# Gated and down stages: two products on GpSimd, the residual on VectorE, half of the rounding subtraction on ScalarE

## The diff under test

In the gated stage, inner tiles 1 and 3 take another way: ScalarE also copies the up tile, with its scale, from PSUM to `work`, and GpSimd multiplies it there with silu; the other four stay as they were. The maxima are taken in three reductions a block (tile 0; tiles 1 and 2; tiles 3 to 5) rather than six. In the down stage ScalarE subtracts the rounding constant of the first half of each block (128 x 1408) and writes bf16, VectorE subtracts and clips the other half, then clips the first; VectorE also adds the residual, in one instruction of 128 x 1024 a block, and GpSimd has no work in the stage. Besides, an all-reduce of a zero column is run on GpSimd at the start, a silu of one column is run on ScalarE ahead of the input's scaling, the input's scaling waits for the input scale alone, and the down scale is computed ahead of the output row. The diff, cut:

```diff
         pq = [carve("x", [PW], BF16) for _ in range(2)]
         o_sb = [carve("x", [BK, D], F32) for _ in range(2)]
 
+        POOLED = (1, 3)
+        OURS = (0, 2, 4, 5)
+        HALVED = PW // 2
         PIECES = 4
         PIECE = PW // PIECES
         SIN_STEPS = 2 * 6
...
 
         def rows(ap, n=NT):
             return ap.unsqueeze(1).to_broadcast([P, n, D])
+
+        def product_done(eng, s, i):
+
+            if i in POOLED:
+                after(eng, "prod_pool", 2 * s + POOLED.index(i) + 1)
+            else:
+                after(eng, "prod", 4 * s + OURS.index(i) + 1)
+
+        def three_before(s, i):
+
+            return (s, i - 3) if i >= 3 else (s - 1, i + 3)
 
         def gated_banks(i):
 
...
                         if i == 0:
                             after(pe, "xqT", s + 1)
                         gate, up = gated_banks(i)
-                        after(pe, "prod", IC * s + i - 2)
+                        before, j = three_before(s, i)
+                        if j in POOLED:
+                            after(pe, "up_out", 2 * before + POOLED.index(j) + 1)
+                            after(pe, "silu", IC * before + j + 1)
+                        else:
+                            after(pe, "prod", 4 * before + OURS.index(j) + 1)
                         for dst, wT in ((gate, wgT), (up, wuT)):
                             for half in range(2 if i == IF else 1):
                                 o = dst[0:P, 0:BT] if i < IF else dst[half * IR:(half + 1) * IR, 0:BT // 2]
...
                 s = t
                 if live(s, NB):
                     after(pe, "pq", s + PIECES)
-                    after(pe, "o_mul", 2 * s - 2)
+                    after(pe, "pq_low", s)
+                    after(pe, "o_mul", s - 1)
                     for k in range(BK):
                         half = k // (BK // 2)
                         for i in range(IC):
...
             act.wait_ge(sem("swd_mm"), 1)
             A(swd_r[:, :], bank1[3][:, 0:D], ACT.Copy).then_inc(sem("act_weights"), 1)
 
-            act.wait_ge(sem("scale_ready"), 1)
+            A(qs[:, 12:13], cols[:, 4:5], ACT.Silu)
+            act.wait_ge(sem("input_scale"), 1)
 
             def scale_input(s):
 
...
                     if live(s, NB):
                         n = BT if i < IF else BT // 2
                         after(act, "gated_mm", IC * s + i + 1)
-                        after(act, "prod", IC * s + i + 1 - SILUS)
+                        act.wait_ge(sem("scale_ready"), 1)
+                        product_done(act, *three_before(s, i))
                         A(silu[:, i % SILUS, 0:n], gated_banks(i)[0][:, 0:n], ACT.Silu, scale=gscale[:, 0, i:i + 1]
                           ).then_inc(sem("silu"), 1)
+                        if i in POOLED:
+                            A(work[:, ds(s * PW + i * BT, BT)], gated_banks(i)[1], ACT.Copy, scale=gscale[:, 1, i:i + 1]
+                              ).then_inc(sem("up_out"), 1)
                 if live(t + 1, NB):
                     scale_input(t + 1)
 
...
                           bias=cols[:, 6:7]).then_inc(sem("pr"), 1)
                 elif live(t, NB):
                     after(act, "pq_sub", t - 1 + (PIECES - 1))
+                    after(act, "pq_whole", t - 2)
                     A(pr[u], work[:, ds(t * PW, PW)], ACT.Identity, scale=qs[:, 5:6], bias=cols[:, 6:7]
                       ).then_inc(sem("pr"), 1)
+                    after(act, "pr", t + 1 + (PIECES - 1))
+                    after(act, "down2_mm", t - 1)
+                    A(pq[u][:, 0:HALVED], pr[u][:, 0:HALVED], ACT.Identity, bias=small[:, 62:63]
+                      ).then_inc(sem("pq_whole"), 1)
 
             steps(act, NB, 2, 3, down_act)
 
...
                     count += 1
             dve.wait_ge(sem("pos_hi"), 1)
             link(TT(pos_hl[:, 1], pos_tab, pos_hl[:, 0], ALU.subtract))
+            TS(small[:, 62:63], cols[:, 6:7], -1.0, None, ALU.mult)
             named(TS(small[:, 60:61], cols[:, 0:1], 1.0, None, ALU.mult), "setup_done")
 
             def split_weight(n, hl, raw):
...
             named(link_reduce, "amax_all")
             dve.wait_ge(sem("gmax"), 1)
             link(TT(qs[:, 2:3], qs[:, 1:2], small[:, SIG:SIG + 1], ALU.mult))
-            link(dve.reciprocal(qs[:, 4:5], qs[:, 2:3]))
+            named(dve.reciprocal(qs[:, 4:5], qs[:, 2:3]), "input_scale")
             link(TS(gscale[:, 0, :], swg[:, :], qs[:, 2:3], None, ALU.mult))
             named(TS(gscale[:, 1, :], swu[:, :], qs[:, 2:3], None, ALU.mult), "scale_ready")
 
-            def largest(s, i):
-
-                after(dve, "prod", IC * s + i + 1)
-                dve.tensor_reduce(pmax[:, ds(s * IC + i, 1)], work[:, ds(s * PW + i * BT, BT if i < IF else BT // 2)],
+            def largest(s, n, lo, hi):
+
+                for i in range(lo, hi):
+                    product_done(dve, s, i)
+                dve.tensor_reduce(pmax[:, ds(s * 3 + n, 1)], work[:, ds(s * PW + lo * BT, min(hi * BT, PW) - lo * BT)],
                                   AX.X, ALU.max, apply_absolute_value=True).then_inc(sem("pmax"), 1)
 
             def gated_dve(t, u):
...
                         after(dve, "xq_whole", t)
                         after(dve, "xqT_mm", t)
                         TS(xqb, x3s, QMAX, -QMAX - 1.0, ALU.min, ALU.max).then_inc(sem("xq"), 1)
-                    if live(s, NB):
+                    if live(s, NB) and i in OURS:
                         n = BT if i < IF else BT // 2
                         after(dve, "silu", IC * s + i + 1)
                         STT(out=work[:, ds(s * PW + i * BT, n)], in0=gated_banks(i)[1][:, 0:n],
                             scalar=gscale[:, 1, i:i + 1], in1=silu[:, i % SILUS, 0:n], op0=ALU.mult, op1=ALU.mult
                             ).then_inc(sem("prod"), 1)
-                    if live(s, NB) and i > 0:
-                        largest(s, i - 1)
+                    if live(s, NB) and i == 2:
+                        largest(s, 0, 0, 1)
+                    if live(s, NB) and i == 4:
+                        largest(s, 1, 1, 3)
                 if live(s, NB):
-                    largest(s, IC - 1)
+                    largest(s, 2, 3, IC)
 
             steps(dve, NB + 1, 2, 3, gated_dve)
 
-            dve.wait_ge(sem("pmax"), NB * IC)
-            named(dve.tensor_reduce(qs[:, 6:7], pmax[:, :], AX.X, ALU.max), "pmax_all")
+            dve.wait_ge(sem("pmax"), NB * 3)
+            named(dve.tensor_reduce(qs[:, 6:7], pmax[:, 0:NB * 3], AX.X, ALU.max), "pmax_all")
             dve.wait_ge(sem("gpmax"), 1)
             link(TT(qs[:, 8:9], qs[:, 7:8], small[:, SIG + 1:SIG + 2], ALU.mult))
+            named(dve.reciprocal(qs[:, 5:6], qs[:, 8:9]), "down_scale")
             dve.wait_ge(sem("act_weights"), 1)
             link(TS(orow[:, :], swd_r[:, :], qs[:, 8:9], None, ALU.mult))
-            named(dve.reciprocal(qs[:, 5:6], qs[:, 8:9]), "down_scale")
 
             def down_dve(t, u):
                 s, w = t - 1, (u + 1) % 2
...
                 elif live(t, NB):
                     after(dve, "pr", t + 1 + more)
                     after(dve, "down2_mm", t - 1)
-                    TS(pq[u], pr[u], -ROUND, QMAX, ALU.add, ALU.min).then_inc(sem("pq_sub"), 1)
+                    TS(pq[u][:, HALVED:PW], pr[u][:, HALVED:PW], -ROUND, QMAX, ALU.add, ALU.min).then_inc(sem("pq_sub"), 1)
                     after(dve, "pq_sub", t + 1 + more)
-                    TS(pq[u], pq[u], -QMAX - 1.0, None, ALU.max).then_inc(sem("pq"), 1)
+                    TS(pq[u][:, HALVED:PW], pq[u][:, HALVED:PW], -QMAX - 1.0, None, ALU.max).then_inc(sem("pq_low"), 1)
+                    after(dve, "pq_whole", t)
+                    TS(pq[u][:, 0:HALVED], pq[u][:, 0:HALVED], QMAX, -QMAX - 1.0, ALU.min, ALU.max).then_inc(sem("pq"), 1)
                 if live(s, NB):
                     after(dve, f"out_stored{w}", landed(s - 2, w, 1))
+                if live(s, NB) and not (isinstance(t, int) and t == NB):
+                    after(dve, "down2_mm", s + 1)
+                    o = o_sb[w].rearrange("p k d -> p (k d)")
+                    TT(o_sb[w], bank2[w][:, :].rearrange("p (k d) -> p k d", k=BK), rows(orow[:, :], BK), ALU.mult
+                       ).then_inc(sem("o_mul"), 1)
+                    after(dve, "o_mul", s + 1)
+                    TT(o, o, h_all[:, ds(s * (BK * D), BK * D)], ALU.add).then_inc(sem("out_ready"), 1)
                 for half in range(2):
-                    if live(s, NB):
+                    if isinstance(t, int) and t == NB:
                         if half == 0:
                             after(dve, "down2_mm", s + 1)
                         o = o_sb[w][:, 2 * half:2 * half + 2, :]
                         TT(o, bank2[w][:, 512 * half:512 * half + 512].rearrange("p (k d) -> p k d", k=2),
                            rows(orow[:, :]), ALU.mult).then_inc(sem("o_mul"), 1)
-                        if isinstance(t, int) and t == NB:
```

(35 more changed lines are left out.)

## The computation

```python
def _act_fake_quant(x, clip_factor):
    scale = jax.nn.sigmoid(clip_factor) * jnp.max(jnp.abs(x)) / QMAX
    return jnp.clip(_ste_round(x / scale), -QMAX - 1.0, QMAX) * scale
...
xq = _act_fake_quant(x, clip_x[0])
gate = jnp.einsum('bsh,ih->bsi', xq, _weight_fake_quant(w_gate))
up = jnp.einsum('bsh,ih->bsi', xq, _weight_fake_quant(w_up))
h = _act_fake_quant(jax.nn.silu(gate) * up, clip_down[0])
return jnp.einsum('bsi,hi->bsh', h, _weight_fake_quant(w_down))
...
h = h + _L0_ffn_ref(_layernorm(h, axis=-1), ...)
```

## Where the time went without the edit

| what | value |
|---|---|
| median of 3 runs | 637.34 us (637.16 to 637.78) |
| profiled execution, its own time | 637.83 us |
| its span in the profile | 636.0 us |
| busy: PE / DVE / ACT / POOL | 491.2 / 503.2 / 368.4 / 297.4 us |
| mean granted TensorE clock | 0.929 of full speed |
| last reduction before the gated stage (DVE, L1282) | starts at 505.83 us |
| first gate matmul (PE, L668) | starts at 516.09 us |
| rounding of two successive blocks in the gated stage (POOL, L1453) | start at 540.70 and 548.28 us |
| reduction of all maxima (DVE, L1322) | starts at 580.00 us |
| first down matmul (PE, L689) | starts at 586.29 us |
| scaling of one block in the down stage (ACT, L908) | 2.73 us |
| last residual add (DVE, L1357) | starts at 632.71 us |

### Profiler output for the unedited kernel

How to read it: one execution, slowest core, us unless ns; L and a number is a source line. 1 busy time by engine, 2 the same in 40 slices (tenths; PEclk the granted TensorE clock), 3 DMA queues, 4 the chain that set the end, 5 groups by cost and what they waited for, 6 DMA issues and landing times.

```text
span 636.0 us, 15764 instructions
## 1 busy us (share of the span) xinstructions
PE 491.2 (77%) x5930; PEld 380.1 (60%) x5930; DVE 503.2 (79%) x1067; ACT 368.4 (58%) x565; POOL 297.4 (47%) x254
## 2 busy tenths in 40 slices
PE   0075898888888888875797799999999168783876
PEld 0054776777777777664687688898988023331433
DVE  8846887888888887674468889989998649997896
ACT  1436877777667777565435574464643258766630
POOL 2010466666666666562544446555565312210463
PEclk9997999999999999778799899999999669997797
DMA  5240000000000100000040000000000000000123
GB/s 137 57 161 18 19 24 25 21 20 17 16 16 16 49 0 3 1 19 18 1 162 19 18 34 18 26 24 16 33 2 2 1 1 0 0 0 2 59 73 132
DMA packets 17450, 19.99 MB, mean 31 GB/s; under 512 B 2389, under 2 KB 14466, under 8 KB 17410
## 3 DMA queue, kind: packets, MB, share of 16 engines
q1 hardware_dynamic: 17410, 19.46, 9.5%
HBM read 11.05 MB, written 4.21 MB: 24 GB/s over the span
## 4 chain that ended last, share of the span: by engine, by line
DVE 31%; PE 30%; issue 16%; ACT 12%; POOL 8%; DVEq 1%; DMA 1%; SPq 0%; ACTq 0%; POOLq 0%
PE bank L408 20%; DVE work L1048 6%; PE bank L689 3%; POOL rstd L1378 3%; PE bank L668 3%; DVE work L1311 3%; ACT work L807 3%; POOL work L1400 2%; DVE stats L1072 2%; POOL work L1397 2%; DVE work L1092 1%; DVE work L1065 1%; ACT work L752 1%; ACT work L835 1%; DVE pmax L1293 1%
## 5 line engine op out<-in xcount | busy, mean ns | idle before, releaser
L1378 POOL TENSOR_TENSOR rstd<-veps,mhalf 128x2 f32<-128x2 f32 x64 | 45.2, 714 | 114.6 <-DVE veps L1136 56.7
L408 PE MATMUL bank<-work,hid_w 128*128 128x256 f16 x768 | 88.3, 276 | 10.1 <-DVE work L1247 10.1
L1048 DVE SCALAR_TENSOR_TENSOR work<-work,bank 128x1024 f32<-128x1024 f32 x64 | 77.7, 1216 | 13.8 <-ACT work L733 12.8
L408 PEld LDWEIGHTS bank<-work,hid_w 128*128 128x128 f16 x768 | 75.8, 99 | 20.8 <-DVE work L1247 8.1
L835 ACT ACTIVATE work<-bank,b_c 128x256 f32<-128x256 f32 x128 | 51.8, 468 | 61.9 <-PE bank L408 61.9
L408 PE MATMUL bank<-hid_w,work 128*128 128x256 f16 x768 | 86.3, 273 | 0.0
L408 PEld LDWEIGHTS bank<-hid_w,work 128*128 128x128 f16 x768 | 75.2, 98 | 8.5
L408 PE MATMUL bank<-work,wqkv_hl 128*128 128x256 f16 x384 | 50.3, 284 | 14.7 <-DVE work L1092 14.7
L1174 DVE TENSOR_TENSOR work<-work 128x1024 f16<-128x1024 f32 x32 | 40.9, 1278 | 24.9 <-ACT work L840 24.8
L408 PEld LDWEIGHTS bank<-work,wqkv_hl 128*128 128x128 f16 x384 | 37.9, 102 | 21.9 <-DVE work L1092 16.0
L689 PE MATMUL bank<-wdT,x_all 128*128 128x256 bf16 x192 | 36.4, 332 | 17.9 <-DVE x_all L1338 10.0
(11 more groups left out here) (204 smaller groups left out, 1187.2 us busy)
## 6 DMA issues: line engine op xcount, KB each, us to landing
work<-x_all SPq DMA_DIRECT2D x16, 256.0 KB, 2.3
out_h<-x_all SPq DMA_DIRECT2D x7, 512.0 KB, 2.9
tokb<-in_x SPq DMA_DIRECT2D x16, 128.0 KB
tokb<-in_x SPq DMA_DIRECT2D x16, 122.0 KB
x_all<-in_w1T SPq DMA_DIRECT2D x1, 1024.0 KB, 5.1
x_all<-in_w2T SPq DMA_DIRECT2D x1, 1024.0 KB, 7.6
h_all<-in_wqkvT SPq DMA_DIRECT2D x1, 768.0 KB, 7.4
work<-in_w_down SPq DMA_DIRECT2D x1, 704.0 KB, 7.9
```

What stands on the lines that cost most here:

```text
L408: mm = pe.matmul(dst, lhs[a], rhs[b], start=first and n == 0, stop=last and n == 2)
L1048: STT(out=f, in0=f, scalar=1.0, in1=bank2[k][:, :], op0=ALU.min, op1=ALU.max).then_inc(sem(name), 1)
L1378: pool.tensor_tensor(rstd[:, (n - 1) % 2, :], veps[:, (n - 1) % 2, :], mhalf[:, :], ALU.pow).then_inc(sem(f"rstd{n}"), 1)
```

## Forecast, written ahead of the run

VectorE was taken to set the gated step, with the wait for the first all-reduce and the down-stage clip also on the path that sets the end. 3.8 + 0.9 + 3 + 6 = 13.7 us saved gave 623.6 us, range 618 to 629 us.

## Measured

About level: a run takes 0.48% more time than it did.

The changed kernel takes 640.83 us against 637.56 us, 20 runs each, in the median: a ratio of 1.0048, 95% interval 1.0034 to 1.0061. It is slower by half a per cent, where 13.7 us of gain were forecast.

| stretch (between two marks of the trace) | before | after | difference |
|---|---|---|---|
| start, to the last reduction ahead of the gated stage | 505.83 | 506.63 | +0.80 |
| from there to the first gate matmul | 10.26 | 9.76 | -0.50 |
| gated stage, to the reduction of all maxima | 63.91 | 74.93 | +11.02 |
| hand-over, to the first down matmul | 6.29 | 8.32 | +2.03 |
| down stage, to the end of the span | 49.71 | 41.16 | -8.55 |

The account below looks back on a forecast made before the run.

Parts of the forecast that it names:

- ScalarE sets a step of about 7.1 us, the gated stage saves 3 us: Gated stage: VectorE's work falls to about 6.1 us, ScalarE's 6.9 us sets the step instead of 7.57 us; about 3 us saved.
- A first use of the all-reduce that the start can pay, 3.8 us saved: Ahead of the gated stage: VectorE's 4.40 us wait comes from a first use, payable at the start; about 3.8 us saved.
- The hand-over to the down stage, for which the sum had only a gain: Between gated and down stages: the second all-reduce has no gap like the first's; the later output row saves 0.4 us.
- The down stage saves 6 us: Down stage: the clip no longer waits for GpSimd's add; 0.85 us saved in each of seven steps, 6 us.
- The earlier start of the input's scaling saves 0.5 us, and the later output row 0.4 us: On the path that sets the end: earlier input scaling saves 0.5 us, the later output row 0.4 us.
- The rival for a slower time: Gated stage: silu waits for GpSimd's stretched products, step about 9.5 us, kernel about 642 us; chance of slower 0.04.
- the prediction's terms without the gated stage: Outside the gated stage: first all-reduce 3.8 us, input scaling and output row 0.9 us, down stage 6 us; 10.7 us.

## Afterwards

### Why the prediction was wrong

The main cause of the slower time is the place of the long maximum of inner tiles 3 to 5 (1.49 us) in VectorE's program order in the gated stage. It stands ahead of the next block's first product, which frees PSUM banks for TensorE, and so it lengthens a ring of waits through TensorE, ScalarE and VectorE, in which the new copies on ScalarE and the maximum of tiles 1 and 2 lie too. A block's step went from 7.57 us to 8.5 to 8.7 us, though VectorE's work in it fell from 7.57 to 6.3 us. With only the maximum of tiles 3 to 5 moved behind two later products, and all work kept, the step was 7.25 us and the kernel took 629.74 us; with six short maxima at their old places it was 7.43 us and 630.73 us; the changed kernel takes 640.83 us. No kernel moved the maximum of tiles 1 and 2 alone.

- **"ScalarE sets a step of about 7.1 us, the gated stage saves 3 us" failed.** The prediction summed each engine's work in a step (6.1 us on VectorE, 6.9 us on ScalarE; the trace has 6.2 to 6.3 and 6.7 to 6.9 us) and took a step near the larger. The sums were close, and the moved maximum shows that a step of 7.25 us was there to be had. What was left out is the order: each engine runs its program in order, and the path from one block's first product to the next block's is 8.63 to 8.71 us long. The sum should have been made along that path as well. The stage lost 11.0 us where 3 us were to be saved: 1.1 us in a steady step (8.71 against 7.57 us), 2.1 us in the one in which TensorE's granted clock fell (9.63 us at a mean of 0.82, where every steady block of before and of the two reordered kernels was at 1.00), and 3.2 us from the last rounding to the reduction of all maxima (19.78 against 16.58 us), where the clock fell again (a mean of 0.82 over its last 11.3 us).
- **"A first use of the all-reduce that the start can pay, 3.8 us saved" failed.** The prediction took GpSimd's gap ahead of the first all-reduce for the cost of a first use, which an all-reduce of a zero column at the start of the kernel would pay. The gap is 5.80 us with that early all-reduce, and 5.77 us without. In all executions profiled, an all-reduce that follows GpSimd's elementwise work closely starts 5.7 to 6.2 us after the end of that work; right behind a memset, at the very start, it began after 0.13 us; and with over 15 us of idle time ahead of it the gap lay hidden, and it started 0.14 us behind its input. So in these kernels the gap comes with each change from elementwise work to an all-reduce, and not with the first alone; what GpSimd does in it no row shows. The Trainium skill says in "GPSIMD Engine Reference", section "Instruction dispatch", that the first call to a freshly loaded kernel pays an instruction-memory load of about 6 us with no visible instruction; the 5.7 to 6.2 us here agree in size. If the gap is such a load, it is paid again at the second change of the same run.
- **The hand-over to the down stage, for which the sum had only a gain, lost 2.0 us for the same reason.** GpSimd's last product ended at 587.57 us, the maxima were ready at 591.50 us, and the all-reduce started at 593.80 us. With the products taken off GpSimd the wait behind the maxima is 0.14 us again, as it was before, where it is 2.30 us in the changed kernel.
- **"The down stage saves 6 us" had the right mechanism, and its size was off.** VectorE's clip no longer stands behind GpSimd's add, and a step is 4.30 us (forecast: 4.3 us on VectorE, 4.6 us on ScalarE, which measured 2.72 + 1.47 = 4.19 us). The stage gained 8.6 us from its first matmul to the end. The mis-sized term is TensorE: I let the clocks mix as before and counted 0.85 us a step. Before, the 24 matmuls of a block took 3.52 us in some blocks and 6.09 us in others, at a granted clock of 0.50; after, from the third block on they take 3.51 to 3.52 us each time, the gaps between them are 0.2 to 0.8 us, and the mean granted clock of the stage rose from 0.78 to 0.90. The exclusive use behind the clip is told in the Trainium skill, "SBUF — State Buffer", section "SBUF: two separate sides": whichever of a two-port VectorE operation and a GpSimd operation starts first blocks the other for its whole length. The traces agree: the clip took 2.92 us beside GpSimd's add and 0.89 us without it, and half its size takes 0.53 us in the changed kernel.
- **"The earlier start of the input's scaling saves 0.5 us, and the later output row 0.4 us" held:** from the last reduction ahead of the gated stage to the first gate matmul it is 10.26 us before and 9.76 us after, and from the use of the second all-reduce's result on VectorE to ScalarE's first instruction 0.78 us before and 0.40 us after.
- **The rival for a slower time, to which I gave 4%, was near in time and wrong in cause.** It had silu wait for GpSimd's products and forecast 642 us. In the changed kernel the idle time ahead of silu is put down to TensorE's banks (19.0 us), and the product on GpSimd takes 1.27 us.

Taken together, the change without its gated part takes 628.19 us, 9.7 us less than the kernel before (637.85 us beside it), where the prediction's terms without the gated stage make 10.7 us. That they come so near is luck: the 3.8 us of the first all-reduce did not come, and the down stage gave 2.9 us more than forecast in this kernel (49.71 to 40.83 us). No variant with GpSimd's products beat 628.19 us (629.74 us is not clear of noise from it): against 7.57 us they save at most 0.3 us in a step, and their hand-over takes 7.60 and 9.38 us, where it takes 5.90 us with the products taken off GpSimd.

### What to carry to other kernels

When work is taken off the engine that sets a step, sum the path from one block's first instruction to the next block's through all in-order queues, not only each engine's work: a longer reduction that needs no answer soon should not stand ahead of the instruction that frees a buffer. If no engine is busy for the whole step, look in the timeline for the instruction that each idle engine waits for, and move work that nobody waits for off that path. Work given to an engine that later has to switch to another kind of instruction also moves the end of its idle time, and can bring out a gap that had been hidden, as the 2.30 us ahead of the second all-reduce here.

### What the runs showed of the hardware that was not expected

- GpSimd needed 5.66 to 6.22 us from the end of its last elementwise instruction to the start of an all-reduce in eight cases of five kernels in which it was not hidden, also when an all-reduce had been run before in the same execution.
- GpSimd's 128 x 512 product took 1.27 us with no VectorE clip beside it and 1.75 to 1.77 us when a clip of 0.69 us had started just before it. Where a product of 1.26 us had started 0.02 us ahead of the clip, the clip took 1.80 us.
- TensorE's granted clock fell in one steady block of the changed kernel's gated stage, behind an idle time of 1.30 us, and that step was 0.9 to 1.2 us longer than its neighbours. It fell again in the last block behind an idle time of 1.29 us; other blocks had an idle time of 1.29 us too and kept the clock, and the rows do not show what tells them apart.
